# Attention divided with channels on partitions, reciprocal as exp(-ln) on ScalarE; normalisations as one subtraction and one product; order of the work searched anew

## The edit

Division. The copy of the attention's output by ScalarE, the four transposes back to tokens, VectorE's reciprocal of 98 x 32, the four transposes of the divided output and ScalarE's copy of those are gone. In their place TensorE forms the sums of the exponentials, already spread over the channels' partitions, by four products of 392 columns with a matrix of ones for each window; ScalarE takes their logarithm and the exponential of its negative (128 x 392 each); and VectorE multiplies the output in PSUM by that (128 x 392), into the tile that the projection reads. The projection's weight is laid out with gaps to match.

Normalisations. In norms "1", "2" and "u" GpSimd subtracts the mean from all four tiles in one instruction, while it does not yet have the scale, and VectorE multiplies by the scale in one; in "x" VectorE does both. GpSimd's two small instructions for norm "1" (the mean less a rounding part) are gone, and the lower half of the split of z goes from GpSimd to VectorE.

Order. All hours of the timetable are new (left out here), and AWAKE has 175 filler products in place of 285.

```diff
 AWAKE = """
-    G: 0x9 2x11
     comb: 31x17
-    fc10: 0x5 5x6 7x5 9x10
...
+    dn: 1x6 31x5
+    fc10: 4x5
...
+    z2T: 0x17
+    zT: 0x8 2x17
 """
...
-            def back(g):
-                take(pe, "oT", g)
-                now(pe, "o_kept", g)
-                for t in range(GT):
-                    last = pe.transpose(bank("oT", g)[0:TOK, 128 * t:128 * (t + 1)], os_[:, cols(t)], ident)
-                last.then_inc(S["o_back"], 1)
-
-            def oT(g):
-                take(pe, "onT", g)
-                now(pe, "o_ready", g)
-                transposes(lambda t: bank("onT", g)[0:C, cols(t)], lambda t: on[:, t, :], "oT_psum")
+            def denominators(g):
+                take(pe, "dn", g)
+                now(pe, "pT_ready", g)
+                for hp in range(HEADS // 2):
+                    last = pe.matmul(bank("dn", g)[32 * hp:32 * (hp + 1), 0:GTOK], sums[:, :, :].rearrange("p h d -> p (h d)"),
+                                     pt_full[:, :, hp, :], start=True, stop=True)
+                last.then_inc(S["den_psum"], 1)
...
-            def normalize(g, L, dst, tiles, signal):
-                now(dve, f"rstd_{L}", g)
-                for t in range(GT):
-                    last = dve.tensor_scalar(dst[:, t, 0:C], tiles(t), mv[L][:, g.j % 2, t, 0:1], rs[L][:, g.j % 2, t:t + 1],
-                                             ALU.subtract, ALU.mult)
-                last.then_inc(S[signal], 1)
+            def scaled(dst, L, scale):
+
+                return dve.tensor_tensor(dst[:, :, :], xc[L][:, :, :], scale.unsqueeze(2).to_broadcast([TOK, GT, C]), ALU.mult)
...
             def ln1n(g):
                 now(dve, "zlo_ready", g, -1)
-                now(dve, "mean_1", g)
-                for t in range(GT):
-                    last = dve.tensor_scalar(z[:, t, :], xg[:, g.j % XBUF, C * t:C * (t + 1)], less[:, g.j % 2, 1, t:t + 1],
-                                             rs["1"][:, g.j % 2, t:t + 1], ALU.subtract, ALU.mult)
-                last.then_inc(S["z_ready"], 1)
+                now(dve, "centred_1", g)
+                now(dve, "rstd_1", g)
+                scaled(z, "1", rs["1"][:, g.j % 2, :]).then_inc(S["z_ready"], 1)
...
-            def heads_sum(g):
-                now(dve, "o_ready", g, -1)
-                now(dve, "o_back", g)
-                o = bank("oT", g)[0:TOK, :].rearrange("p (t h d) -> p t h d", t=GT, d=2 * HD)
-                dve.reciprocal(rz[:, :, :], o[:, :, :, HD]).then_inc(S["o_recip"], 1)
-
             def heads_out(g):
-                now(dve, "oT_psum", g, -1)
+                now(dve, "proj_psum", g, -1)
+                now(dve, "o_psum", g)
                 now(dve, "o_recip", g)
-                o = bank("oT", g)[0:TOK, :].rearrange("p (t h d) -> p t h d", t=GT, d=2 * HD)
-                dve.tensor_tensor(on[:, :, :].rearrange("p t (h d) -> p t h d", d=HD), o[:, :, :, 0:HD],
-                                  rz[:, :, :].unsqueeze(3).to_broadcast([TOK, GT, HEADS, HD]), ALU.mult)\
-                    .then_inc(S["o_ready"], 1)
+                dve.tensor_tensor(ot[:, :], bank("o0", g)[:, 0:GTOK], rz[:, :], ALU.mult).then_inc(S["o_ready"], 1)
...
             def gpn(g):
                 now(dve, "xlo_ready", g, -1)
                 now(dve, "x_scale", g)
-                for t in range(GT):
-                    last = dve.tensor_scalar(xn[:, t, :], tu[:, g.j, C * t:C * (t + 1)], mv["x"][:, g.j % 2, t, 0:1],
-                                             v3[:, g.j % 2, 4, t:t + 1], ALU.subtract, ALU.mult)
-                last.then_inc(S["xn_ready"], 1)
+                now(dve, "centred_x", g)
+                scaled(xn, "x", v3[:, g.j % 2, 4, :]).then_inc(S["xn_ready"], 1)
+
+            def centre_x(g):
+                now(dve, "xn_ready", g, -1)
+                now(dve, "meanvar_x", g)
+                dve.tensor_tensor(xc["x"][:, :, :], tu[:, g.j, :].rearrange("p (t c) -> p t c", c=C),
+                                  mv["x"][:, g.j % 2, :, 0].unsqueeze(2).to_broadcast([TOK, GT, C]), ALU.subtract)\
+                    .then_inc(S["centred_x"], 1)
...
-            def mean_less(g):
-
-                now(pool, "z_ready", g, -2)
-                now(pool, "rstd_1", g)
-                pool.tensor_tensor(less[:, g.j % 2, 0, :], ve["1"][:, g.j % 2, :], rs["1"][:, g.j % 2, :], ALU.mult).then_inc(S["mean_1"], 1)
-                now(pool, "mean_1", g, 0, 0)
-                pool.tensor_tensor(less[:, g.j % 2, 1, :], mv["1"][:, g.j % 2, :, 0], less[:, g.j % 2, 0, :], ALU.subtract)\
-                    .then_inc(S["mean_1"], 1)
-
-            def split_low(g):
-
-                now(pool, "zhi_ready", g)
-                pool.tensor_tensor(zhl[:, :, 1, :], z[:, :, :], zhl[:, :, 0, :], ALU.subtract).then_inc(S["zlo_ready"], 1)
+            def centre_1(g):
+
+                now(pool, "z_ready", g, -1)
+                now(pool, "meanvar_1", g)
+                pool.tensor_tensor(xc["1"][:, :, :], xg[:, g.j % XBUF, :].rearrange("p (t c) -> p t c", c=C),
+                                   mv["1"][:, g.j % 2, :, 0].unsqueeze(2).to_broadcast([TOK, GT, C]), ALU.subtract)\
+                    .then_inc(S["centred_1"], 1)
+
+            def centre_2(g):
...
+            def centre_u(g):
...
-            def keep_o(g):
-                if g.n == 0:
-                    now(act, "sums_psum", g)
-                now(act, "o_back", g, -1)
-                now(act, "o_psum", g)
-                copy(os_[:, :], bank("o0", g)[:, 0:GTOK], "o_kept")
-
-            def oT(g):
-                now(act, "proj_psum", g, -1)
-                now(act, "oT_psum", g)
-                copy(ot[0:C, :], bank("onT", g)[0:C, 0:GTOK], "oT_ready")
+            def sums_log(g):
+                now(act, "o_ready", g, -1)
+                now(act, "den_psum", g)
+                tables("exp and ln")
+                act.activation(rz[:, :], bank("dn", g)[:, 0:GTOK], ACT.Ln).then_inc(S["den_log"], 1)
+
+            def sums_recip(g):
+                now(act, "den_log", g)
+                tables("exp and ln")
+                act.activation(rz[:, :], rz[:, :], ACT.Exp, scale=-1.0).then_inc(S["o_recip"], 1)
...
```

More of the change, by code:

```diff
@@ L476 @@
[L476 to L481 removed]
+    hot: 2022
@@ new lines @@
+    zT: 2921 3394 4547 4847 8606 9577 10904 12154 13759 15368 16442 17831 19516 20392 22164 27417 30326 33256
+        34633 36492 39330 42783 44970 48076 49882 52125 55152 57054 60593 62688 64904 70170
+    eoff: 2939
+    k: 3421 3859 4726 5068 8830 9842 11117 12490 13966 15595 16626 18032 19752 20635 22369 28382 31502 33471
+        36100 39114 41199 44448 46140 48505 51078 53622 55722 58050 61431 63986 68216 70529
+    v: 3451 3889 4865 5886 9014 10657 11187 12406 14289 16077 16747 18956 20152 21611 27486 30884 32043 35350
+        37931 39426 43895 44651 46643 49937 52515 54386 57074 59766 62612 67325 70095 70955
@@ new lines @@
+    q: 3536 3729 4696 6098 8800 9939 11290 12338 14046 15625 17257 18062 19878 21166 27058 29320 31532 33442
+        37068 39085 41169 44477 46169 48475 50302 53592 55752 58080 61401 64016 68186 70499
+    s0: 3638 4574 5364 6841 9277 10192 11393 13409 14724 15925 17512 19434 20674 26582 28952 31281 32161 35078
+        37799 40080 44016 45532 47467 50083 53090 54997 58342 60397 63093 66908 69769 71039
+    s1: 3768 4764 5511 6923 9379 10424 12042 13786 14910 16665 17594 19661 20937 26892 29433 31363 33350 36157
+        38434 40800 44263 45928 47748 50659 53267 55791 58790 61023 63689 67409 70198 72037
@@ new lines @@
+    o0: 5455 6544 8214 9604 10571 12218 14201 15395 17072 18101 19917 21518 26706 28550 31692 33961 36916 39223
+        42013 44997 46314 47982 50556 53358 55966 58551 60621 64693 66494 69694 71931 73769
+    o1: 5482 6571 8558 9784 10785 12298 14539 15422 17099 18198 20103 22584 26733 29113 31876 33988 36943 39250
+        42040 45094 46760 48839 50583 53385 56448 58578 60748 64720 66521 69721 72128 73991
+    pT3: 5594 6336 7939 9193 10524 12567 14154 15281 16578 17985 19782 22045 25265 28451 31149 32929 35716 38820
+        41848 44613 46900 48239 50476 52377 55452 57935 60768 63175 66021 69646 71783 73614
@@ new lines @@
+    dn: 5731 6474 8305 9470 10834 12736 14469 15516 16832 18128 19944 22290 26782 29043 31924 34068 36846 39153
+        42273 45024 47102 48769 51364 53011 56378 58598 61322 64800 68762 70729 71958 73878
+    o2: 5801 6591 8633 9804 10805 12377 14559 15488 17119 18302 20123 22604 26753 29133 31896 34008 36963 39270
+        42213 45114 47172 48859 50603 53405 56468 58720 60954 64740 67209 69861 72148 74011
+    o3: 5830 6620 8662 9899 11156 12704 14588 15816 17216 18331 20284 22711 26852 29162 31994 34037 36992 39299
+        42242 45143 47201 48888 51434 53434 56543 58749 60983 64769 68832 70359 72237 74086
@@ new lines @@
+    G: 11567 12642 14619 15189 16007 17676 19331 20340 21774 25180 28249 29548 32468 35492 37490 39608 43792
+        45438 46830 50983 53206 53954 57808 60648 63838 66159 68312 70280 74183 75891 77568 78729
```

(123 more changed lines are left out.)

709 lines of the change are left out of this document (303 added, 406 removed).

## The program it belongs to

```python
def _L0_conv_ref(x, ...):
    y = _ln(x, ln1_w, ln1_b)                       # norm "1"
    win = shifted windows of 7 x 7 tokens of y
    q, k, v = split(win @ qkv_w.T + qkv_b)         # 8 heads of 8 channels
    attn = softmax((q * scale) @ k^T + bias + mask)
    out = (attn @ v) @ proj_w.T + proj_b
    x = x + out
    z = _ln(x, ln2_w, ln2_b)                       # norm "2"
    h = gelu(z @ fc1_w.T + fc1_b)
    h = _ln(h, ln3_w, ln3_b)                       # norm "3", 256 channels
    return x + (h @ fc2_w.T + fc2_b)
t = _L0_conv_ref(x)
t = t + _L1_attn_ref(_ln_t(t), ...)                # norm "u"
t = t + _L1_ffn_ref(_ln_t(t), ...)                 # norm "x", 8 experts, top 2
```

## The kernel as it stood

| what | value |
|---|---|
| time, median of 3 runs | 1025.2 us (1021.57 to 1025.56) |
| the profiled execution's own time | 1019.95 us |
| its span on the slowest core (core 1) | 1018.1 us |
| TensorE busy | 922.0 us, 91% |
| VectorE busy | 804.1 us, 79%, 3344 instructions |
| ScalarE busy | 748.0 us, 73% |
| GpSimd busy | 635.8 us, 62% |
| mean granted TensorE clock, cores 0 to 7 | 0.969 to 0.978 |
| spans, cores 0 to 7 | 1008.7 to 1018.1 us |
| table loads of ScalarE | 72, together 92.4 us |

### Its profile

The page is one execution under the profiler, slowest core; times in us unless marked ns, Lnnn a source line. Parts: engine busy times, 40 slices in busy tenths (PEclk is TensorE's granted clock), DMA queues, the critical chain, the costliest instruction groups (busy, mean ns, idle before and its releaser), DMA issues. The chain is left out here.

```text
span 1018.1 us, 30565 instructions; the slowest of 8 cores (1008.7 to 1018.1 us)
## 1 busy us (share of the span) xinstructions
PE 922.0 (91%) x10129; PEld 602.3 (59%) x10129; DVE 804.1 (79%) x3344; ACT 748.0 (73%) x1526; POOL 635.8 (62%) x1102
## 2 busy tenths in 40 slices
PE   5867998988999999998899899998899999989998
PEld 2545776776746566565566566656556666444444
DVE  5448899999898899788889998988878987575532
ACT  1434676866697897886888788987789789866664
POOL 2697866666685567656747567666467755476432
PEclk9869999999799999999999999999999999999999
DMA  8100000000012101111100111111021101113122
GB/s 178 23 1 10 6 11 6 10 6 7 6 51 57 45 10 42 34 42 42 42 26 23 45 38 42 42 47 42 19 61 38 33 26 55 33 42 105 57 70 64
DMA packets 30855, 39.14 MB, mean 38 GB/s; under 512 B 7336, under 2 KB 30082, under 8 KB 30436
## 3 DMA queue, kind: packets, MB, share of 16 engines
q1 hardware_dynamic: 30700, 37.19, 13.6%
HBM read 33.49 MB, written 3.69 MB: 37 GB/s over the span
## 5 line engine op out<-in xcount | busy, mean ns | idle before, releaser
L1818 ACT ACTIVATE ht<-ps,packed 128x392 f32<-128x392 f32 x512 | 274.0, 588 | 43.8 <-PE ps L1100 25.3
L1110 PE MATMUL ps<-ht,we 128*64 128x392 f32 x1024 | 196.1, 508 | 4.3 <-DVE yg L1465 1.4
L1100 PE MATMUL ps<-xs,we_hi 128*128 128x392 f16 x512 | 170.3, 333 | 8.3 <-DVE yg L1465 3.3
L1100 PE MATMUL ps<-xs,we_lo 128*128 128x392 f16 x512 | 168.5, 329 | 0.0
L1566 POOL TENSOR_TENSOR sc<-sc,mx 113x392 f32<-113x392 f32 x128 | 109.3, 861 | 56.3 <-DVE mx L1286 55.7
L1465 DVE SCALAR_TENSOR_TENSOR yg<-ps,packed,gb 128x392 f32<-128x392 f32 x128 | 77.5, 617 | 54.9 <-DMA gb<-gates 27.8
L1110 PEld LDWEIGHTS ps<-ht,we 128*64 128x64 f32 x1024 | 63.7, 136 | 82.0 <-issue 65.0
L1655 ACT ACT_TABLE_LOAD x72 | 92.4, 1283 | 12.7 <-DMA packed<-in_wts 7.4
L1538 POOL TENSOR_TENSOR rs<-ve,cs 98x4 f32<-98x4 f32 x96 | 98.5, 1027 | 5.2
L1100 PEld LDWEIGHTS ps<-xs,we_hi 128*128 128x128 f16 x512 | 51.3, 100 | 77.0 <-issue 27.3
L1532 POOL TENSOR_TENSOR ve<-mv,cs 98x4 f32<-98x4 f32 x96 | 22.0, 232 | 116.6 <-DVE mv L1239 116.4
(11 more groups left out here) (205 smaller groups left out, 2272.6 us busy)
## 6 DMA issues: line engine op xcount, KB each, us to landing
gb<-gates SPq DMA_DIRECT2D x128, 196.0 KB, 3.7
out_y<-yo SPq DMA_DIRECT2D x32, 98.0 KB
xg<-in_x SPq DMA_DIRECT2D x29, 98.0 KB
bias<-in_rel SPq DMA_DIRECT2D x1, 1200.5 KB, 13.4
bias<-in_w SPq DMA_DIRECT2D x2, 512.0 KB
packed<-in_wts SPq DMA_DIRECT2D x1, 871.5 KB, 6.2
gb<-in_amask SPq DMA_DIRECT2D x2, 300.1 KB
we<-in_w SPq DMA_DIRECT2D x1, 512.0 KB
```

Source lines behind the costliest of these rows:

```text
L1100: last = pe.matmul(bank(f"in{b}", g)[:, 0:GTOK], we1[half][:, 128 * b:128 * (b + 1)], xs[:, g.j % 2, :], start=(half == 0), stop=(half == 1))
L1110: last = pe.matmul(bank(f"out{p}", g)[C * e:C * (e + 1), 0:GTOK], we2[:, b, :], ht[:, b % 8, :], start=(h == 0), stop=(h == 1), skip_group ...
L1818: act.activation(ht[:, b % 8, :], bank(f"in{b}", g)[:, 0:GTOK], ACT.Gelu, bias=be1[:, b:b + 1], scale=1.0 / WSCALE).then_inc(S["h_ready"], 1)
```

## A guess before measuring

TensorE, busy for 922 of 1018 us, was taken as the bound. About 32 us less TensorE work and 5 us less idle time gave 1025 - 32 - 5 = 988 us, with a range of 964 to 1012 us.

## Timing with the edit

New time over old: 0.9639, so faster.

The changed kernel takes 986.5 us, median of 4 runs (984.4 to 990.0), against 1024.2 us for the kernel before; the ratio is 0.9639, with a 95% interval of 0.9602 to 0.9676. That is 1.5 us from the predicted 988 us. In five of the experiments one or two executions had the cores of a die at a lowered clock; the times and ratios leave these executions out (one of the expectations counts one of them, and says 1033 us where 1031.5 us is given).

The account below looks back on a forecast made before the run.

Parts of the forecast that it names:

- 32 us of TensorE's work: On TensorE: transposes gone less new sums nets 17 us, filler 15 us less; together about 32 us less.
- 5 us of its waits: Ahead of the transposes of z, z2, u and xn: shorter chains give TensorE back 5 us of idle time.
- TensorE's own work bounds the kernel: TensorE, busy for 922 of 1018 us, is the bound; other engines lie at 62 to 79%.
- The old transposes: On TensorE: transposes back, 20.6 us, and those of the divided output, 16.3 us, both go.
- The new sums: On TensorE: four products of 392 columns in each of 32 groups cost 16 to 25 us, say 20.
- The filler's fall: On TensorE: filler falls from 285 products, 38.9 us, to 175, about 24 us: 15 us less.
- order was not worth a term of its own: The timetable of all engines: the prediction's sum gives the new order no separate term.
- The rival of the prediction: Logarithm and exponential between GELUs cost two extra table loads in most groups; TensorE waits for PSUM banks: 1040 us, chance 0.05.
- the normalisations are off the path, worth a few us: VectorE and GpSimd are not the bound; shorter chains ahead of transposes give TensorE a few us, taken as 5 us.
- VectorE's relief: On VectorE: four times some 42 us go, 71 us and the 18 us split of z come: near 80 us less.

## Looking back

### Why the number was right and the reason for it was not

The forecast was 988 us, and the change took 986.5 us. But the sum behind it, 32 us of TensorE's work and 5 us of its waits, does not describe what happened, and that the numbers met was luck. Below, the order is the timetable by which every engine's steps are sorted, which the change replaced, and filler products are products whose result nobody reads, put in to keep TensorE busy.

- **That TensorE's own work bounds the kernel, so that what is taken off it comes off the time, was wrong.** This is the step that failed, and it carried 32 of the 37 us. With the new products for the sums made twice over, TensorE had 21.4 us more to do in the changed kernel, and the time rose by 4 us, about a fifth of that (the noise leaves room for none of it and for up to about half); its idle time fell from 94.0 to 82.1 us. With 110 more filler products, some 15 us, it rose by 5 us. And in the old order, with the new division and copies in place of its logarithm and exponential, TensorE's new products took 29.5 us where the old transposes had taken 36.9 us, yet the time was 8 us longer. A busy share of 91% was read as a bound, while part of the idle time could take up work.
- **The terms of the sum.** The old transposes were 36.9 us, as said. The new sums were put at 20 us and cost 28.1 us, 0.88 us a group and not 0.63 us. The price was misread: a float32 product of 392 columns is two records in the trace, and four records of the experts' row were taken for four products. Counted rightly, four of the experts' products took 1.53 us (196.1 us for 128 fours), and an estimate for the sums in 32 groups would have been 33 us (eight records of 0.51 us, four at a time) to 49 us. They took less than either, so that 20 us was not further off is luck too. The filler's fall was 14.6 us, as said. The busy time did fall by 32.5 us, near the forecast 32, but only 23 us of it stand in rows whose work changed. The 5 us of waits that shorter chains should give back ahead of the transposes of z, z2, u and xn did not come: the idle time there rose from 18.0 to 30.8 us, and TensorE's idle time as a whole fell by 2.1 us.
- **That order was not worth a term of its own was wrong.** With the division and the normalisations both changed but the order left as it was, the kernel took 1096.7 us, 72 us more than before. With the old steps in the new order (98 table loads, one buffer doubled) it took 1089.2 us. Neither the parts nor the order gives the gain; only the two together do. Table loads do not explain this: with both parts and copies in place of the logarithm and the exponential, the kernel took 1032.4 and 1036.4 us in the old order and 990.1 us in the new.
- **The rival of the prediction, table loads that make TensorE wait, was the right danger.** It put them at two extra loads in most groups and 1040 us. In the old order 40 extra loads, 51 us of ScalarE, came, and with the division alone the kernel took 1101.1 us; with the logarithm and exponential replaced by copies of the same size, and so without these loads, it took 1031.5 us. So the loads cost 70 us, more than their own length. In one stretch a load of 1.28 us started only once the sums were there and delayed the GELU behind it, TensorE stood for 2.54 us, and then it worked for 6 us at a mean granted clock of 0.72. What the rival named, the wait for the PSUM banks of the division, was the smaller part: TensorE waited 11.3 us for the logarithm that frees the sums' bank, and 35.1 us for GELUs and the experts' activations (without the loads 0.5 and 11.9 us). The changed kernel has 110 loads, and without the 12 that are the division's own it took 990.1 us, no less. The Trainium skill, ScalarE: Activation LUTs, "What ACT_TABLE_LOAD costs", gives 1283 ns for a load, and the trace agrees; the 1380 ns of drain that it adds do not show here, where the logarithm began 1.30 us after the load did.
- **That the normalisations are off the path, worth a few us, was wrong within the new order and right in the old.** With the old normalisations in the changed kernel it took 1037.0 us, 50 us more. The profiled execution had 33.6 us more of TensorE's idle time, 17.6 us of it ahead of the transposes of z, z2, u and xn, and 19.4 us more of busy time at a lower clock (0.960 against 0.977), although TensorE's products were the same. In the old order, with the table loads out of the way, adding the new normalisations gave 1032.4 and 1036.4 us against 1031.5 us, nothing.
- **The size of VectorE's relief was overrated.** It was put at 80 us and was 58 us: the products of 98 x 256 took 0.57 to 0.70 us in place of 0.44 us, so that the five new instructions of a group, put at 71 us in all, cost 97 us.

The main cause of the measured gain is thus that the new steps, normalisations with less VectorE work and a division without a way back to tokens, were put in an order made for them, in which the 12 table loads of the division cost nothing. Taking away either shows it: without the order 1096.7 us, without the normalisations 1037.0 us, with both 986.5 us. What stays open is how much of the 50 us is VectorE's time as such, and how much the misfit of the longer steps to an order found for shorter ones; what the division alone is worth in the new order, as the old division was not run there with the new normalisations; and what the old steps would give in an order searched anew for them. So that the new steps were needed for a gain, and not only a new search, is not shown.

### What to carry to other kernels

The span is busy time plus idle time of any engine, so a fall in the busiest engine's time beside an equal fall of the span proves nothing: add work to that engine and see what it costs, here about a fifth, and with the noise half at most. When a row's price is carried over, compare its count with the number of calls in the program first: here a call was two records. In a kernel whose engines run fixed lists of steps, price a new step by what it delays behind it, table loads above all, and judge it only together with an order made for it. A part that is worth nothing in one order (0 us here) can be worth 50 us in another.

### What the runs showed of the hardware

Some of VectorE's instructions with both operands in SBUF took much longer beside a GpSimd instruction. Lines from the timelines of VectorE and GpSimd in the changed kernel (start, us):

```profile
513.87 1.04 DVE L1441 TENSOR_TENSOR diff<-best 98x4 f32<-98x4 f32 x1
517.18 0.41 DVE L1290 TENSOR_TENSOR x<-ps,xg 98x256 f32<-98x256 f32 x1
518.31 0.41 DVE L1401 TENSOR_TENSOR xcx<-tu,mvx 98x256 f32<-98x256 f32 x1
521.77 1.30 DVE L1240 TENSOR_TENSOR xn<-xcx,v 98x256 f32<-98x256 f32 x1
```

```profile
513.87 1.02 POOL L1626 TENSOR_TENSOR yg<-yg 128x392 f32<-128x392 f32 x1
518.02 1.57 POOL L1530 TENSOR_TENSOR rs<-ve,cs 98x4 f32<-98x4 f32 x1
521.76 1.03 POOL L1629 TENSOR_TENSOR yg<-yg 128x392 f32<-128x392 f32 x1
```

A subtraction of 4 columns took 1.04 us beside a GpSimd instruction of 1.02 us that began with it, and the product for xn took 1.30 us beside one of 1.03 us, where its mean is 0.70 us. The sum that reads PSUM took 0.41 us. It was not always VectorE that was slower: the subtraction for xn took 0.41 us, its mean being 0.54 us, inside a GpSimd instruction of 1.57 us whose mean is 1.05 us. The Trainium skill, SBUF — State Buffer, "Who interferes with whom", says that a VectorE instruction with two SBUF inputs and a GpSimd instruction that reads SBUF exclude each other; these cases of the trace agree. The change moved work to GpSimd and gave VectorE such instructions. That this is why its relief was smaller than forecast is likely, but no run took GpSimd's work away to show it.

TensorE's clock was lower in runs with more pauses: the mean over the cores was 0.940 with 149.6 us of idle time in the profiled core, 0.960 with 127.6 us, 0.977 with 94.0 us and 0.982 with 82.1 us. The sum of the pauses does not fix the clock, though: it was 0.972 both in the kernel before, with 96.1 us of idle time, and in the one with the new division and copies in the old order, with 111.4 us. In one stretch a wait was followed by slower products: with the new division in the old order, a product of the experts' first layer took 0.53 us behind the wait of 2.54 us, and 0.33 us before it.
